# Squares of the RWKV channel keys on one engine, and attention scores computed in one orientation

## The diff under test

All eight squares of a step go to ScalarE, each behind its relu; GpSimd's function for them goes. In the attention the second score computation goes, with the transposed maxima and the matrices that it needed. VectorE subtracts the maxima from the scores in PSUM and writes the result to SBUF, ScalarE takes the exponential there in place, TensorE transposes the probabilities in six blocks of up to three heads, and ScalarE copies them from PSUM. The two evictions of each half of the attention output are merged into one.

```diff
-                    squares(s)
...
-                    for m in range(1, FB, 2):
-                        pool.wait_ge(ck_relu.sem, ck_relu.at(s, m + 1))
-                        nc.gpsimd.tensor_tensor(kf[:, m, :], relu[:, 1, :], relu[:, 1, :], ALU.mult).then_inc(ck_sq[1].sem, 1)
...
-                        if m % 2 == 0:
-                            wait(ck_relu, s, m + 1)
-                            if m == 0:
-                                wait(cv_ready, later(s, -1))
-                            nc.scalar.activation(kf[:, m, :], relu[:, 0, :], ACT.Square).then_inc(ck_sq[0].sem, 1)
+                        wait(ck_relu, s, m + 1)
+                        if m == 0:
+                            wait(cv_ready, later(s, -1))
+                        nc.scalar.activation(kf[:, m, :], relu[:, m % 2, :], ACT.Square).then_inc(ck_sq[m % 2].sem, 1)
...
-    HG = [(b, h, min(REP, HB - h)) for b in range(NB) for h in range(0, HB, REP)]
+    HG = [(h, min(REP, HEADS - h)) for h in range(0, HEADS, REP)]
...
-            LOADS = 16 * (18 + 4)
+            LOADS = 16 * 17
...
-                        wait(st_ready, s, p - 1)
+                        wait(s_ready, s, p - 1)
...
-                        wait(mx_made, s, p)
+                        wait(sub_made, s, p)
...
-                def maxima(s, p):
-                    wait(mx_made, s, p + 1)
-                    if p >= 1:
-                        wait(mT_out, s, p)
-                    nc.tensor.transpose(ps_mT[0:HEADS, 0:BOTH], mx[0:BOTH, p % 2, :], identb[0:BOTH, 0:BOTH]
-                                        ).then_inc(mT_ready.sem, 1)
-
-                def scores_transposed(s, p):
-                    wait(mT_out, s, p + 1)
-                    wait(e_out, s, p) if p >= 1 else wait(e_out, later(s, -1))
-                    for i in range(2):
-                        first = (2 * p + i) * T
-                        for g, (b, h, m) in enumerate(HG):
-                            dst = ps_st[0:m * T, (i * NG + g) * T:(i * NG + g + 1) * T]
-                            nc.tensor.matmul(dst, kbd[:, p % 2, i, b, h:h + m, :].rearrange("p h k -> p (h k)"), QK[:, 0, b, first:first + T],
-                                             start=True, stop=False)
-                            a = nc.tensor.matmul(dst, sel[:, g, 0:m * T], aug[:, p % 2, i * T:(i + 1) * T], start=False, stop=True)
-                    a.then_inc(st_ready.sem, 1)
+                def probabilities_transposed(s, p):
+                    wait(e_out, s, p + 1)
+                    wait(pT_out, s, p) if p >= 1 else wait(pT_out, later(s, -1))
+                    for g, (h, m) in enumerate(HG):
+                        if m < REP and p >= 1:
+                            wait(oT_out, s, p)
+                            pe.sem_inc(carrier, 1)
+                        dst = ps_st[0:m * T, g * BOTH:(g + 1) * BOTH] if m == REP else ps_x[0:m * T, 0:BOTH]
+                        a = nc.tensor.transpose(dst, PR[0:BOTH, p % 2, h * T:(h + m) * T], ident[0:BOTH, 0:BOTH])
+                    a.then_inc(pT_ready.sem, 1)
...
                 def exponentials(s, p):
-                    wait(st_ready, s, p + 1)
...
+                    wait(sub_made, s, p + 1)
+                    nc.scalar.activation(PR[0:BOTH, p % 2, :], PR[0:BOTH, p % 2, :], ACT.Exp, scale=float(HD) ** -0.5
+                                         ).then_inc(e_out.sem, 1)
+
+                def probabilities(s, p):
+                    wait(pT_ready, s, p + 1)
                     wait(o_ready, s, p - 1) if p >= 2 else wait(o_ready, later(s, -1))
-                    nc.scalar.activation(PT[:, p % 2, :, :], ps_st[0:RK, 0:2 * NG * T].rearrange("p (i x) -> p i x", i=2),
-                                         ACT.Exp, scale=float(HD) ** -0.5).then_inc(e_out.sem, 1)
+                    full = NG - 1
+                    nc.scalar.activation(PT[:, p % 2, 0:full, :].rearrange("p g q -> p (g q)"), ps_st[0:RK, 0:full * BOTH],
+                                         ACT.Copy)
+                    nc.scalar.activation(PT[0:T, p % 2, full, :], ps_x[0:T, 0:BOTH], ACT.Copy).then_inc(pT_out.sem, 1)
...
+                    nc.vector.tensor_reduce(of, scores, AX.X, ALU.max).then_inc(mx_made.sem, 1)
+                    wait(mx_made, s, p + 1)
+                    wait(pT_ready, s, p - 1) if p >= 2 else wait(pT_ready, later(s, -1))
+                    nc.vector.tensor_tensor(PR[0:BOTH, p % 2, :].rearrange("p (b h k) -> p b h k", b=NB, k=T), scores,
+                                            mx[0:BOTH, p % 2, :].rearrange("p (b h a) -> p b h a", b=NB, a=1
+                                                                           ).to_broadcast([BOTH, NB, HB, T]), ALU.subtract
+                                            ).then_inc(sub_made.sem, 1)
```

More of the change, by code:

```diff
@@ L595, in _ @@
                 nc.gpsimd.memset(reset[:].rearrange("p (n t) -> p n t", t=TP)[:, :, 0:1], 2 * NEVER).then_inc(zeroed, 1)
-                credit(pool, ve1, ve2, rs1_made, rs2_made, ck_sq[1], sigmoid, gated, res2)
+                credit(pool, ve1, ve2, rs1_made, rs2_made, sigmoid, gated, res2)
                 def root(mv, vr_, rs_, stats, ve, done, step):
@@ L617, in step @@
                     residual2(s)
-                def squares(s):
-                    pool.wait_ge(cv_ready.sem, cv_ready.at(later(s, -1)))
-                    for m in range(1, FB, 2):
-                        pool.wait_ge(ck_relu.sem, ck_relu.at(s, m + 1))
-                        nc.gpsimd.tensor_tensor(kf[:, m, :], relu[:, 1, :], relu[:, 1, :], ALU.mult).then_inc(ck_sq[1].sem, 1)
                 def low_pieces(s, qs):
@@ L826, in _ @@
             def _(act):
-                credit(act, t1_out, t2_out, a_out, e_out, ck_relu, ck_sq[0], xk_high, cr_out, cv_out)
+                credit(act, t1_out, t2_out, a_out, e_out, ck_relu, *ck_sq, xk_high, cr_out, cv_out)
                 wait = lambda m, s, j=None: act.wait_ge(m.sem, m.at(s, j))
@@ L1243, in attention @@
         vbd = sb("vbd", [RK, 2, 2, HEADS, VC])
-        mx = sb("mx", [P, 2, HEADS], BF16)
-        aug = sb("aug", [AUG, 2, 2 * T], BF16)
-        PT = sb("PT", [RK, 2, 2, NG * T])
+        mx = sb("mx", [P, 2, HEADS])
+        PR = sb("PR", [P, 2, HEADS * T])
+        PT = sb("PT", [RK, 2, NG, BOTH])
         inv = sb("inv", [P, 2, HEADS])
@@ L1306, in attention @@
         mx_made = made("mx_made", PAIRS)
+        sub_made = made("sub_made", PAIRS)
         inv_made = made("inv_made", PAIRS)
@@ L1320, in attention @@
         s_ready = made("s_ready", PAIRS)
-        mT_ready = made("mT_ready", PAIRS)
-        st_ready = made("st_ready", PAIRS)
+        pT_ready = made("pT_ready", PAIRS)
         o_ready = made("o_ready", PAIRS)
@@ L1331, in attention @@
         hr_made = made("hr_made", 2 * PAIRS)
-        mT_out = made("mT_out", PAIRS)
+        pT_out = made("pT_out", PAIRS)
         e_out = made("e_out", PAIRS)
@@ L1372, in _ @@
                                   (cs, "cos_sin"), (hmask, "head_mask"), (vmask, "value_mask"), (negk, "causal"),
-                                  (identb, "identb"), (sel, "select"), (iota8, "iota8"), (absent, "absent"), (carry, "carry"),
+                                  (identb, "identb"), (iota8, "iota8"), (absent, "absent"), (carry, "carry"),
                                   (spare, "spare"), (upto, "upto"), (ones, "onesb")):
                     nc.sync.dma_start(dst[:], t[name]).then_inc(w_in, 16)
-                for p in range(2):
-                    for i in range(2):
-                        nc.sync.dma_start(aug[32:AUG, p, i * T:(i + 1) * T], t["causalT"]).then_inc(w_in, 16)
                 sp.wait_ge(zero_rows, 1)
@@ L1416, in keys_by_head @@
                         wait(qk_copied, s)
-                        wait(st_ready, later(s, -1))
+                        wait(s_ready, later(s, -1))
                     if p >= 2:
-                        wait(st_ready, s, p - 1)
+                        wait(s_ready, s, p - 1)
                     for i in range(2):
@@ L1458, in _ @@
                 wait = lambda m, s, j=None: pe.wait_ge(m.sem, m.at(s, j))
-                credit(pe, t1_ready, qk_ready, v_ready, s_ready, mT_ready, st_ready, o_ready, oT_ready, p_ready, t2_ready,
+                credit(pe, t1_ready, qk_ready, v_ready, s_ready, pT_ready, o_ready, oT_ready, p_ready, t2_ready,
                        lg_ready, counted)
                 pe.wait_ge(w_in, LOADS)
-                pe.wait_ge(const, 3)
+                pe.wait_ge(const, 2)
                 pe.wait_ge(zero, 4)
@@ L1507, in values_scores @@
                     if p >= 1:
-                        wait(mx_made, s, p)
+                        wait(sub_made, s, p)
                     else:
-                        wait(mx_made, later(s, -1))
+                        wait(sub_made, later(s, -1))
                         wait(rot_made, s)
@@ L1520, in values_scores @@
                     a.then_inc(s_ready.sem, 1)
-                def maxima(s, p):
```

(51 more changed lines are left out.)

12 lines of the change are left out of this document (1 added, 11 removed).

## What the kernel has to compute

```python
kf = jnp.einsum('btc,fc->btf', xk, Wck[l])          # 1024 channels
kf = jnp.square(jax.nn.relu(kf))
kv = jnp.einsum('btf,cf->btc', kf, Wcv[l])
...
scores = jnp.einsum('bqhd,bkhd->bhqk', q, k) / math.sqrt(hd)   # 16 heads of 16
scores = jnp.where(causal, scores, -1000000000.0)
probs = jax.nn.softmax(scores, axis=-1)
attn = jnp.einsum('bhqk,bkhd->bqhd', probs, v).reshape(Bb, Tt, d) @ Wproj
```

## Where the time went without the edit

| what | value |
|---|---|
| time, median of 3 runs (lowest, highest) | 2036.28 us (2033.95, 2042.35) |
| the profiled execution: its own time, its span | 2042.32 us, 2040.5 us |
| busy over the span: TensorE, VectorE, ScalarE, GpSimd | 81%, 67%, 31%, 31% |
| stretch of 400 to 1000 us (RWKV), busy of 600 us: TensorE, VectorE, ScalarE, GpSimd | 540.3, 564.5, 244.1, 222.8 us |
| stretch of 1340 to 1600 us (attention), busy of 260 us: TensorE, VectorE, ScalarE, GpSimd | 236.0, 103.8, 41.5, 80.3 us |
| granted TensorE clock there: 400 to 700, 700 to 1000, 1340 to 1450, 1450 to 1600 us | 0.99, 0.98, 0.90, 0.84 |
| squares on GpSimd (L624) | 64, mean 1541 ns, 98.6 us busy |
| TensorE waiting for the relu (L896) before channel keys (L763), 400 to 1200 us | 14.9 us in 20 waits |
| TensorE waiting for the probabilities (L1673) before L1548, 1225 to 1710 us | 8.1 us in 13 waits |

### One profiled run, no edit

The page is one execution under the profiler, slowest core; times in us unless marked ns, Lnnn a source line. Parts: engine busy times, 40 slices in busy tenths (PEclk is TensorE's granted clock), DMA queues, the critical chain, the costliest instruction groups (busy, mean ns, idle before and its releaser), DMA issues. The chain is left out here.

```text
span 2040.5 us, 27544 instructions
## 1 busy us (share of the span) xinstructions
PE 1650.8 (81%) x9776; PEld 1215.3 (60%) x9776; DVE 1363.6 (67%) x2391; ACT 628.1 (31%) x1309; POOL 642.0 (31%) x668
## 2 busy tenths in 40 slices
PE   7635989889988899988997789899898983999920
PEld 5423766667766667666665556656565552777720
DVE  4778999999999999999988232452723323554434
ACT  0012344433444433444432211111111112565500
POOL 2821333334332433333333332224232222000046
PEclk9867999999999999999998878979798875999965
DMA  4310000010000100000000110000000003233213
GB/s 168 139 58 21 1 1 16 6 49 0 1 16 11 43 1 1 16 11 32 1 1 0 66 70 1 1 1 24 0 13 10 6 19 134 73 128 134 79 56 95
DMA packets 31832, 76.80 MB, mean 38 GB/s; under 512 B 6520, under 2 KB 19168, under 8 KB 28000
## 3 DMA queue, kind: packets, MB, share of 16 engines
q1 hardware_dynamic: 28128, 65.81, 9.2%
q0 software_dynamic: 3584, 9.44, 1.6%
HBM read 58.73 MB, written 16.52 MB: 37 GB/s over the span
## 5 line engine op out<-in xcount | busy, mean ns | idle before, releaser
L784 PE MATMUL rw_ps_tok<-rw_Wcv,rw_kf 128*128 128x256 f32 (+1 forms) x1280 | 282.9, 381 | 0.0
L784 PEld LDWEIGHTS rw_ps_tok<-rw_Wcv,rw_kf 128*128 128x128 f32 (+1 forms) x1280 | 227.0, 179 | 54.7 <-issue 11.5
L763 PE MATMUL rw_ps_mat<-rw_xk,rw_Wcks 128*128 128x288 f16 x1536 | 208.2, 295 | 44.8 <-ACT rw_relu L896 19.9
L709 PE MATMUL rw_ps_mat<-rw_xa,rw_Wa 128*128 128x288 f32 x768 | 215.2, 438 | 9.0 <-DVE rw_xa L1050 9.0
L763 PEld LDWEIGHTS rw_ps_mat<-rw_xk,rw_Wcks 128*128 128x128 f16 x1536 | 149.4, 101 | 101.3 <-ACT rw_relu L896 29.3
L624 POOL TENSOR_TENSOR rw_kf<-rw_relu 128x576 f32<-128x576 f32 x64 | 98.6, 1541 | 306.9 <-ACT rw_relu L896 306.9
L709 PEld LDWEIGHTS rw_ps_mat<-rw_xa,rw_Wa 128*128 128x128 f32 x768 | 152.6, 204 | 63.3 <-issue 14.8
L1425 POOL TENSOR_TENSOR at_kbd<-at_QK,at_hmask 128x288 f32<-128x288 f32 x128 | 82.0, 671 | 189.6 <-PE at_ps_st L1538 183.4
L680 PE MATMUL rw_ps_t<-ident,rw_xn 128*128 128x128 f32 (+1 forms) x320 | 49.3, 279 | 84.7 <-DVE rw_xn L1002 61.6
L1131 DVE RECIPROCAL rw_BB<-rw_PP 128x1152 f32<-128x1152 f32 x16 | 117.4, 7339 | 0.0
L2257 PE MATMUL ep_ps_y<-ep_W2s,ep_hids 128*128 128x256 f16 (+1 forms) x960 | 108.3, 273 | 6.8 <-ACT ep_hids L2297 4.5
(11 more groups left out here) (214 smaller groups left out, 3336.8 us busy)
## 6 DMA issues: line engine op xcount, KB each, us to landing
ep_W<-in_W SPq DMA_DIRECT2D x16, 1024.0 KB, 6.5
tok_pT<-in_patchesT SPq DMA_DIRECT2D x4, 1728.0 KB, 12.1
tok_pR<-in_patches SPq DMA_DIRECT2D x4, 1536.0 KB, 15.7
exp_in<-at_zeros SPq DMA_DIRECT2D x4, 1152.0 KB, 7.8
rw_Wck<-in_Wck SPq DMA_DIRECT2D x16, 256.0 KB, 2.6
rw_Wcv<-in_Wcv SPq DMA_DIRECT2D x4, 1024.0 KB, 5.9
ep_xr<-exp_in SPq DMA_DIRECT2D x8, 512.0 KB, 4.1
exp_out<-ep_y SPq DMA_DIRECT2D x8, 512.0 KB, 3.1
```

The source lines that it names most:

```text
L709: a = nc.tensor.matmul(ps_mat[:, 2 * dst_pair + h, 0:HALF], w(b), x(b)[:, h * HALF:(h + 1) * HALF], start=(b == 0), stop=(b == NB - 1))
L763: a = nc.tensor.matmul(ps_mat[:, 2 * (m % 2) + h, 0:HALF], Wcks[:, w, b * FF + m * P:b * FF + (m + 1) * P], xk[:, x, b, h * HALF:(h + 1) * ...
L784: a = nc.tensor.matmul(ps_tok[0:r, bank_of(s, 2, i), 0:D], kf[:, m, first:first + r], Wcv[:, m, :], start=(m == 0), stop=(m == FB - 1))
```

## Expected

TensorE was taken as the longer line in RWKV and the pace of an attention pair; 2036 - 38 (attention) - 2 (table loads) + 16 (squares) = 2012 us, 8 in 10 between 1986 and 2034.

## Timing with the edit

The kernel now needs 1.7% less time.

| | before | after |
|---|---|---|
| time, median (lowest, highest) | 2039.32 us (2033.95, 2045.03), 4 runs | 2007.04 us (2003.40, 2008.41), 4 runs |
| ratio, 95% interval | | 0.9834 (0.9808, 0.9861) |
| span of the profiled execution | 2040.5 us | 2001.6 us |

A forecast was written before the change was run, and what follows sets the result against it.

The forecast's parts named there:

- The squares: RWKV: four more ScalarE squares a step free the matmul banks later, taken as 1 us in each of 16 steps: plus 16 us.
- the time given back to VectorE: RWKV: without GpSimd's four squares VectorE regains some 3.6 us a step, but where it already waits for TensorE.
- the forecast sum: Whole kernel: 2036 - 38 - 2 + 16 = 2012 us.
- The attention: Attention, paced by TensorE: 51 us saved in 32 pairs less what is given back, net minus 36 to 40 us.
- The work saved: Attention, TensorE: 2.57 us of score matmuls and 0.14 go, six transposes (1.1 us) come; 1.6 us a pair, 51 us.
- The transpose of the maxima: Attention, TensorE: this small transpose goes, saving some 0.14 us a pair.
- What is given back: Attention: 7 us for probabilities copied twice, 8 us where VectorE holds TensorE around routing and the next norms.
- the second copy: Attention: probabilities leave PSUM in two copies, about 0.4 us more exposed in 17 pairs without a query-key slot behind (7 us).
- somewhat more: Attention: the 51 us saved in 32 pairs grows somewhat where the clock is granted lower; no size given.
- The table loads: Start of the attention stage: fewer table loads, perhaps 2 us saved.
- The strongest way to the other side: ScalarE limits channel keys, 2.5 us a step lost (plus 40); chain-held attention gains only 25; about 2050 us; no own chance.

## Review

### Why the prediction was right, and where its sizes were off

**The main cause.** The kernel is faster because TensorE, which sets the pace of the attention, no longer computes the scores a second time. With the attention half alone the kernel was 49.0 us faster (ratio 0.9751), and a pair took 9.92 instead of 11.24 us on a TensorE that was busy nearly throughout. Making VectorE's new subtraction twice, which lengthens the new chain by about 0.8 us a pair, cost 4 to 9 of 26 us. The squares work against it: alone they made the kernel 14.3 us slower (ratio 1.0064). The merged evictions of the attention output, part of the same half, were not run apart; TensorE's wait for them was 0.6 us before.

**The squares, forecast at plus 16 us, measured plus 15.0 in the steps of RWKV.** The forecast was that ScalarE's burst of relus, squares and exponentials would free TensorE's banks about 1 us later in a step, and that the time given back to VectorE would be worth nothing, as it falls where VectorE waits. The first held: the channel keys took TensorE 18.8 us more, busy and idle together, or 1.25 us a step. With the four added squares left out they took as long as before (252.4 us against 253.0) and the kernel was 26.0 us faster. The second held in part. VectorE's wait for the output projection went from 15.6 to 116.7 us, and with a GpSimd product put back beside VectorE, at unchanged squares, the kernel moved by only 2.5 us. But some of VectorE's delay had held TensorE: its time for the output projection fell by 5.7 us with the change, and with the added squares left out and none on GpSimd the kernel was 11.6 us faster than before. So a cost a little above the forecast and a gain that it had put at nothing gave nearly the forecast sum, which is partly luck.

**The granted clock is not the cause of the RWKV loss.** It went from 0.98 to 0.97 between 223 and 1100 us, and TensorE's channel keys were 12.8 us longer busy. But with the RWKV code of before and 0.97 as well, in three kernels that differ from before only in the attention, the RWKV steps took 931.7, 933.0 and 933.0 us, against 931.7. The longer matmuls were made up for by shorter waits for ScalarE.

**The attention, forecast at minus 38 us, measured minus 48.8: the mis-sized term.** Three of its parts were off.

- The work saved was taken as 1.6 us a pair, 51 us. Six transposes took 0.91 us, not 1.1. The transpose of the maxima, taken as 0.14 us, does fill 0.14 us of the timeline of before (1381.03 to 1381.17 us). But the product with the values went from 1.07 to 1.56 us, which the forecast did not see: the new grouping of heads (five groups of three and one of one, instead of four of three and two of two) leaves one group of 36 rows. An iteration shrank by 1.32 us, 42 us in 32 pairs. With that group made as high as the others the product took 1.10 us and the kernel was faster by another 16 to 20 us.
- What is given back was taken as 15 us and was 10: TensorE's wait for the probabilities grew by 2.6 us (forecast 7) and those for the norms and the routing by 7.4 us (forecast 8). The forecast had the second copy cost 0.4 us in 17 pairs; TensorE waited for the probabilities 14 times, as before the change, at most 0.8 instead of 0.6 us.
- The clock was named only as "somewhat more". What the granted clock lacks went from 0.16 of 507 us to 0.14 of 458 us, 17 us less. That all of this is time gained is an estimate; no run shows it apart.

**The table loads, forecast at minus 2 us, measured minus 3.4** between the last channel values and the first value product of the attention, with five loads fewer to wait for. Whether all of that is the loads was only read from the traces.

**The strongest way to the other side** had ScalarE as the limit of the channel keys at 2.5 us a step, and the attention held by its new chain. The first happened, at half that size (1.25 us a step), the second did not: the attention half gained 49.0 us.

### What to carry to other kernels

Before taking work off a neighbour engine because it slows a busy one, ask who waits for whom at the end of the stretch. VectorE was busy for 94% of RWKV, and yet its relief, which made it wait 101 us longer, was worth about 12 us at most and 2.5 us once ScalarE was the limit. Four instructions of 0.68 us a step, added to an engine busy for 41%, cost 26 us, because they stood between a matmul and the release of its banks. When a change regroups small matmuls, look at the instructions whose number it leaves alone: a remainder group much lower than the others can take back a quarter of the gain, and padding it with zero rows gave that back here. In a loop that TensorE bounds, price the work removed by the distance of two equal rows of the timeline, not by the busy time of its groups. A change in the granted clock counts in full only where no wait follows that can absorb it: compare busy and idle time together.

### What the runs showed of the hardware

- **A low matmul in a run of high ones holds up the weight loads.** With a group of 36 rows at the end of each half, 24 instructions took 1.56 us; with all at 108 rows, 1.10 us; the pause is about 0.23 us a half. Groups of 108 and 72 rows mixed took 1.07 us. The kernel before shows the same on the mask product: its weights, 36 rows high, are loaded only after 0.46 us of idle time, as the matmul of 128 rows ahead ends (rows of before):

```profile
1383.08 0.68 PE L1516 MATMUL at_ps_a<-at_kbd,at_QK 128*36 128x288 f32 x2
...
1383.68 0.09 PEld L1518 LDWEIGHTS at_ps_a<-at_negk,at_identb 36*36 36x36 bf16 x1 [0.46 <-issue]
1383.69 0.29 PE L1518 MATMUL at_ps_a<-at_negk,at_identb 36*36 36x288 bf16 x1
```

  Weights of 68 rows do not wait like this, though they too are bf16 behind f32 weights of 128 rows, so the type is not the reason (groups of before on the weight loader, idle time last):

```profile
L1538 PEld LDWEIGHTS at_ps_st<-at_aug,at_sel 68*108 68x108 bf16 x256 | 34.2, 134 | 0.0
...
L1518 PEld LDWEIGHTS at_ps_a<-at_negk,at_identb 36*36 36x36 bf16 x128 | 11.6, 91 | 64.2 <-issue 64.2
```

  The Trainium skill, in "TensorE: Matmul & The Clock Gate", section "Step-by-step: what each phase is for", says that weights are loaded ahead of running matmuls when the row groups do not conflict or the background buffer is the target, and that the row count does not matter to the timing of the load. For 108 rows beside 72 the trace agrees, as the loads run beside the matmuls (1.07 us for all 24); weights of 36 rows were not loaded ahead, though the load itself took only 0.09 us.

- **GpSimd and VectorE slow each other where they meet.** A VectorE instruction with two tiles in SBUF took 0.81 us alone and 1.70 us with a GpSimd product of 128x576 beside it. A copy of 128x32 took 0.20 us alone and 1.02 us beside one, and ended within 0.1 us of it (rows of before):

```profile
644.43 1.81 POOL L624 TENSOR_TENSOR rw_kf<-rw_relu 128x576 f32<-128x576 f32 x1 [3.20 <-ACT rw_relu L896]
645.27 1.02 DVE L1045 COPY rw_dh<-rw_h 128x32 f32<-128x32 f32 x1
...
694.20 0.20 DVE L1045 COPY rw_dh<-rw_h 128x32 f32<-128x32 f32 x1
```

  The GpSimd product itself took from 1.15 to 2.28 us. The Trainium skill, in "GPSIMD Engine Reference", section "1. Specifications", lists the SBUF interfaces as shared with VectorE, with contention for VectorE instructions in a 2-port mode or with two inputs in SBUF; the trace agrees for the instruction with two inputs, and in which mode the copy ran is not shown.

- **A lower granted clock costs little where a wait for another engine follows.** Four profiled executions have the same RWKV code, that of before. Their granted clock from 223 to 1100 us was 0.98, 0.97, 0.97 and 0.97. TensorE's channel keys were busy for 208.2, 211.5, 215.4 and 215.3 us and idle for 44.8, 41.0, 37.3 and 37.3 us, 252.5 to 253.0 us together, and the RWKV steps took 931.7, 931.7, 933.0 and 933.0 us. With the four added squares on ScalarE the granted clock was 0.96 or 0.97. No run shows what brings it down to the lower of its two levels (1.2 instead of 2.4 GHz) there.
